# Output halves taken from PSUM by ScalarE and VectorE, GpSimd left with the adds, and another rule for when value steps are issued

**Profile.** The page is one execution under the profiler, slowest core; times in us unless marked ns, Lnnn a source line. Parts: engine busy times, 40 slices in busy tenths (PEclk is TensorE's granted clock), DMA queues, the critical chain, the costliest instruction groups (busy, mean ns, idle before and its releaser), DMA issues. The chain is left out here.

```text
span 3615.7 us, 54576 instructions
## 1 busy us (share of the span) xinstructions
PE 3524.2 (97%) x20584; PEld 2506.3 (69%) x20584; DVE 2101.8 (58%) x4033; ACT 1367.8 (38%) x2592; POOL 2093.0 (58%) x804
## 2 busy tenths in 40 slices
PE   8999999799999999999999999999986999999999
PEld 6888888455555555555555555555536999999999
DVE  4444444677777777777777777777733222222222
ACT  2111111246566656556655565566552000000000
POOL 1222211369999999999999999999980111111110
PEclk9999999789999999999999999999997999999999
DMA  4333333412202211220221122022005222222221
GB/s 149 104 101 101 109 107 92 95 36 65 59 20 65 71 34 44 65 65 13 69 67 42 37 65 65 24 60 65 19 16 161 88 70 93 70 93 70 86 76 53
DMA packets 275845, 251.86 MB, mean 70 GB/s; under 512 B 58184, under 2 KB 212296, under 8 KB 275536
## 3 DMA queue, kind: packets, MB, share of 16 engines
q1 hardware_dynamic: 267344, 248.94, 24.0%
q10 hardware_dynamic: 8320, 0.52, 0.2%
HBM read 151.88 MB, written 96.47 MB: 69 GB/s over the span
## 5 line engine op out<-in xcount | busy, mean ns | idle before, releaser
L856 POOL TENSOR_TENSOR p_probs<-p_probs 128x2048 f32<-128x2048 f32 (+3 forms) x474 | 1753.4, 3708 | 175.9 <-PE p_o L975 84.0
L1032 DVE TENSOR_REDUCE p_mx<-p_sm 128x1 f32<-128x512 f32 (+3 forms) x2240 | 1387.6, 668 | 395.6 <-PE p_sm L934 242.3
L888 ACT ACTIVATE p_probs<-p_st 128x512 f32<-128x512 f32 (+1 forms) x2240 | 1161.9, 588 | 678.0 <-PE p_sum L975 274.4
L934 PE MATMUL p_sm<-p_k_st,p_q_st 96*128 96x512 f32 x1536 | 603.1, 419 | 4.1 <-DVE p_mx L1032 1.4
L958 PE MATMUL p_st<-p_q_st,p_k_st 98*128 98x512 f32 x1536 | 602.5, 430 | 3.0 <-ACT p_probs L888 2.4
L975 PE MATMUL p_o<-p_probs,p_v_st 128*32 128x512 f32 (+3 forms) x5120 | 572.9, 537 | 0.0
L1211 POOL TENSOR_TENSOR p_res<-p_x,p_bias 128x1024 f32<-128x1024 f32 x32 | 76.7, 2397 | 748.3 <-DMA out_dram<-p_res 700.3
L958 PEld LDWEIGHTS p_st<-p_q_st,p_k_st 98*128 98x128 f32 x1536 | 284.3, 191 | 281.4 <-ACT p_probs L888 207.4
L934 PEld LDWEIGHTS p_sm<-p_k_st,p_q_st 96*128 96x128 f32 x1536 | 288.2, 192 | 153.0 <-DVE p_mx L1032 84.2
L220 POOL TENSOR_TENSOR p_rot<-p_by_cos,p_by_sin 128x1280 f32<-128x1280 f32 x32 | 94.7, 2961 | 482.2 <-DVE p_by_sin L363 482.2
L93 PE MATMUL p_qkv<-p_w_hi,p_xt_hi 128*128 128x512 f32 x768 | 309.4, 403 | 2.5 <-DVE p_xt_lo L349 2.5
(11 more groups left out here) (125 smaller groups left out, 4053.4 us busy)
## 6 DMA issues: line engine op xcount, KB each, us to landing
p_q_st<-q_halves SPq DMA_DIRECT2D x192, 256.0 KB, 4.5
p_x<-in_L_attn_hidden_states SPq DMA_DIRECT2D x64, 512.0 KB, 4.5
q_halves<-p_f_hi SPq DMA_DIRECT2D x32, 512.0 KB, 3.3
q_halves<-p_f_lo SPq DMA_DIRECT2D x32, 512.0 KB, 4.1
o_halves<-p_o_hi SPq DMA_DIRECT2D x64, 256.0 KB, 2.2
o_halves<-p_o_lo SPq DMA_DIRECT2D x64, 256.0 KB, 2.1
p_o_hi<-o_halves SPq DMA_DIRECT2D x32, 512.0 KB, 4.2
p_o_lo<-o_halves SPq DMA_DIRECT2D x32, 512.0 KB, 5.3
```

What stands on the lines that cost most here:

```text
L856: pool.tensor_tensor(total, total, probs[:, t % NP, :, q0:BANK], ALU.add).then_inc(add_ok, 1)
L888: act.activation(out, src, ACT.Exp, scale=SM_SCALE).then_inc(p_ok, 1)
L934: mm = pe.matmul(sm[:, at, :], queries(h0), k_st[u][0:MROW, x * BANK:(x + 1) * BANK], start=True, stop=True)
L1032: dve.tensor_reduce(out, src, AX.X, ALU.max).then_inc(piece_used, 1)
```

**Old kernel.**

| what | value |
|---|---|
| profiled execution, its own time | 3617.44 us |
| its span in the profile | 3615.7 us |
| TensorE, VectorE, ScalarE, GpSimd busy, whole span | 97%, 58%, 38%, 58% |
| VectorE and ScalarE busy in 1250 to 1500 us | 194.29 and 150.10 of 250 us |
| GpSimd per chunk: copy of the upper half, subtraction for the lower | 0.61 and 1.29 us |
| ScalarE's copy out of PSUM, 128x512 | 0.60 us |
| VectorE's product for a chunk, 128x512, an operand in PSUM | 0.69 us |
| value steps and unbroken runs of them on TensorE, 1500 to 1518.6 us | 8 in 6 runs |

**Computes.**

```python
xn = _layernorm(x)                       # x: (2, 2048, 1024)
# attention: 32 query heads, 8 key/value heads, head size 32, rotary positions
logits = jnp.einsum('bhqd,bhkd->bhqk', q, k) * scale
logits = jnp.where(causal[None, None], logits, jnp.finfo(logits.dtype).min)
attn = jax.nn.softmax(logits, axis=-1)
out = jnp.einsum('bhqk,bhkd->bhqd', attn, v)
out = out.transpose(0, 2, 1, 3).reshape(bsz, q_len, NH * HD) @ Wo.T
# ffn: base = xn @ W_base.T + b_base, plus the LoRA products of the two best of 8 experts
return x + out + ffn(xn)
```

**Modification.** ScalarE makes the upper half from the row-sum bank in PSUM, into which VectorE now writes its product; VectorE makes the lower half from the same bank. GpSimd loses both. The next chunk's row sums wait for the lower half. In the planner, a value step is chosen when at least two maxima banks and three logits banks wait to be read (before: three of both); at equal numbers maxima are now issued ahead of logits; and the cost of the mask product in a maxima bank is set lower.

```diff
@@ -621,7 +621,7 @@
             return [("exp", g, ENDS[t])] + ([("take", *chunk_before)] if j == 0 and g + c else [])
         added = [x for x in sums.adds if sums.added[x] == t]
         return ([("add", g, added[-1])] if added else []) + (
-            [("norm", *chunk_before)] if t == sums.chunk_sums[c][0] and g + c else [])
+            [("lower", *chunk_before)] if t == sums.chunk_sums[c][0] and g + c else [])
 
     def event(self):
 
@@ -648,11 +648,11 @@
         fed = {k: self.behind(k) for k in ("max", "logits")}
         feed = [k for k in fed if k in can]
         if "value" in can:
-            full = min(fed.values()) == RING
+            full = fed["max"] >= 2 and fed["logits"] == RING
             go_on = self.mode == "values" and all(fed[k] for k in feed)
             if full or go_on or not feed:
                 return "value"
-        return min(feed, key=lambda k: (fed[k], k == "max")) if feed else None
+        return min(feed, key=fed.get) if feed else None
 
     def run(self, kind, parts):
 
@@ -681,7 +681,7 @@
                 _, i, _, x = use
                 wide = BANK if use[0] == "whole" else (i % PER + 1) * P
                 heads = 1 if use[0] == "whole" else x
-                end = self.run(kind, [full(wide)] * heads + ([full(x * P)] if use[0] == "part" else []))
+                end = self.run(kind, [full(wide)] * heads + ([("full", max(62, 0.453 * x * P))] if use[0] == "part" else []))
                 self.finish(("found", g, n), end)
                 self.post("dve", ("bank", g, n), 150 + 1.045 * heads * wide + 145 * (n in LARGEST_AFTER), [("found", g, n)])
             self.orders["pe"].append(("max", g, n))
@@ -710,10 +710,10 @@
             if what == "weigh" and t in LAST:
                 self.post("act", ("take", g, c), 600, [("value", g, e)] + ([("norm", *divmod(n - 2, CH))] if n > 1 else []))
             if what == "sum" and t == sums_of(g).chunk_sums[c][-1]:
-                free = [("halves", *divmod(n - 2, CH))] if n > 1 else []
-                self.post("dve", ("norm", g, c), 2350, [("value", g, e), ("take", g, c)] + free)
-                self.post("pool", ("halves", g, c), 1900, [("norm", g, c)])
-                self.post("sp", ("store", g, c), 760, [("halves", g, c)])
+                self.post("dve", ("norm", g, c), 2350, [("value", g, e), ("take", g, c)])
+                self.post("act", ("upper", g, c), 600, [("norm", g, c)])
+                self.post("dve", ("lower", g, c), 690, [("upper", g, c)])
+                self.post("sp", ("store", g, c), 760, [("lower", g, c)])
             if e == NE - 1 and g + 2 < GROUPS:
                 for c in range(CH):
                     self.post("sp", ("load", g + 2, c), 4060, [("value", g, e) if c == 0 else ("load", g + 2, c - 1)])
@@ -741,7 +741,6 @@
         o_raw = s.sb("o_raw", [P, 2, BANK], F32)
         sum_t = s.sb("sum_t", [P, BANK], F32)
         recip_t = s.sb("recip_t", [P, BANK // HD], F32)
-        o_n = s.sb("o_n", [P, 2, BANK], F32)
         o_hi = s.sb("o_hi", [P, 2, BANK], F32R)
         o_lo = s.sb("o_lo", [P, 2, BANK], F32R)
         st = s.ps("st", [P, RING, BANK])
@@ -834,15 +833,6 @@
                 pool.wait_ge(set_ok, 2 + u)
                 pool.memset(k_st[u][MROW:KROWS, :].bitcast(F32), 1.0).then_inc(set_ok, 1)
 
-            def halves(g, c):
-                n = CH * g + c
-                wait_alone(pool, norm_ok, n + 1, waited)
-                wait_after_start(pool, o_out[c % 2], 32 * (CH // 2 * g + c // 2))
-                pool.tensor_copy(o_hi[:, c % 2, :], o_n[:, c % 2, :]).then_inc(oh_ok, 1)
-                pool.wait_ge(oh_ok, n + 1)
-                pool.tensor_tensor(o_lo[:, c % 2, :], o_n[:, c % 2, :], o_hi[:, c % 2, :].bitcast(F32),
-                                   ALU.subtract).then_inc(ol_ok, 1)
-
             def add(g, t):
 
                 sums = sums_of(g)
@@ -855,11 +845,8 @@
                     pool.wait_ge(add_ok, NA * g + sums.adds.index(t))
                 pool.tensor_tensor(total, total, probs[:, t % NP, :, q0:BANK], ALU.add).then_inc(add_ok, 1)
 
-            for kind, g, n in plan["pool"]:
-                if kind == "add":
-                    add(g, n)
-                else:
-                    halves(g, n)
+            for _, g, t in plan["pool"]:
+                add(g, t)
 
         @block.scalar
         def _(act):
@@ -893,8 +880,17 @@
                 act.wait_ge(v_ok, NE * g + sums_of(g).weighed(LAST[c]))
                 act.activation(o_raw[:, c % 2, :], o_ps[:], ACT.Copy).then_inc(o_left, 1)
 
+            def upper(g, c):
+
+                n = CH * g + c
+                act.wait_ge(norm_ok, n + 1)
+                wait_after_start(act, o_out[c % 2], 32 * (CH // 2 * g + c // 2))
+                act.activation(o_hi[:, c % 2, :], sum_ps[:], ACT.Copy).then_inc(oh_ok, 1)
+
             for kind, g, n in plan["act"]:
-                if kind == "exp":
+                if kind == "upper":
+                    upper(g, n)
+                elif kind == "exp":
                     exponential(g, n)
                 elif kind == "high":
                     take_high(g, n)
@@ -989,7 +985,7 @@
                 c, sums = STEPS[t][0], sums_of(g)
                 mine = sums.chunk_sums[c]
                 if t == mine[0]:
-                    wait_after_start(pe, norm_ok, CH * g + c)
+                    wait_after_start(pe, ol_ok, CH * g + c)
                 into = [k for k, step in enumerate(sums.adds) if sums.added[step] == t]
                 if into:
                     pe.wait_ge(add_ok, NA * g + into[-1] + 1)
@@ -1052,12 +1048,19 @@
                               recip_t[:].unsqueeze(2).broadcast_to([P, BANK // HD, HD])).then_inc(recip_ok, 1)
                 dve.wait_ge(recip_ok, 2 * n + 2)
                 dve.wait_ge(o_left, n + 1)
-                wait_after_start(dve, ol_ok, n - 1)
-                dve.tensor_tensor(o_n[:, c % 2, :], o_raw[:, c % 2, :], sum_ps[:], ALU.mult).then_inc(norm_ok, 1)
+                dve.tensor_tensor(sum_ps[:], o_raw[:, c % 2, :], sum_ps[:], ALU.mult).then_inc(norm_ok, 1)
+
+            def lower(g, c):
+
+                dve.wait_ge(oh_ok, CH * g + c + 1)
+                dve.tensor_tensor(o_lo[:, c % 2, :], sum_ps[:], o_hi[:, c % 2, :].bitcast(F32),
+                                  ALU.subtract).then_inc(ol_ok, 1)
 
             for kind, g, n in plan["dve"]:
                 if kind == "norm":
                     normalise(g, n)
+                elif kind == "lower":
+                    lower(g, n)
                 elif ORDER[n][0] == "turn":
                     low(g, n)
                 else:
```

**Forecast.** TensorE was taken to bound the attention, busy 249.4 of 250 us. A tenth fewer runs (17 us) and a tail gain under 1 us led to 3596 us, range 3565 to 3626.

**After the run.** The edit hardly moved the run time (+0.41%).

The kernel takes 3629.17 us after the change (median of seven runs, 3625.95 to 3632.61), against 3614.20 us for the kernel before in the same comparison: 15.0 us slower, a ratio of 1.0041 with a 95% interval of 1.0030 to 1.0051. The profiled execution took 3630.07 us, with a span of 3628.3 us.

What follows compares the result with a forecast made beforehand.

Steps and rivals of the forecast that it cites:

- the term to watch: TensorE in the attention: switching between full-height matmuls and value steps, about 600 runs at 0.29 us, 175 us.
- Its smallest term: In a run's 0.29 us on TensorE: 0.08 us for the last value step, 0.97 against 0.89 us.
- the 122 us taken off GpSimd: GpSimd's queue: 1.29 us and the 0.61 us copy per chunk, over 64 chunks; adds and row sums come earlier.
- The way to the other side: TensorE's order: weaker condition splits value-step pairs, a tenth more runs, 3632 us; chance 0.22 for slower by over 0.2%.
- Its other half: VectorE and ScalarE pushed into late banks, counted with the tenth more runs in the 3632 us; no separate size.
- the sign of the rule's effect: TensorE's value steps: less delay makes runs somewhat fewer or rare waits vanish; a tenth fewer runs are 17 us.

Runs made afterwards that it cites:

- the split pairs: Kernel before, with full-height work issued ahead of a run's second value step in 45 or 90 places: 3628.03 and 3643.96 us, against 3613.83 us.

**Why the prediction was wrong.**

The main cause of the 15 us is the new rule for value steps (the products of exponentials with the values, or with ones for the row sums, on 32 output rows a head). It takes one as soon as two maxima banks and three logits banks wait to be read. It broke TensorE's value steps into 572 unbroken runs where there had been 527, and a run costs TensorE about 0.33 us beyond its products. Three measurements show it. With the old rule put back alone the kernel took 3609.9 instead of 3629.2 us, with 531 runs. With the new order of issue but the halves still on GpSimd it took 3630.6 us, the same as the whole change. And when 45 further runs were made in the old order, with nothing else touched, 3613.8 us became 3628.0 us, and 3644.0 us with 90. Of the 15 us by which the attention grew between the two traces, 13 us are time at the edges of runs. The rule was taken back with the other planner changes in place; it was not timed alone in the kernel before.

What was right:

- That TensorE bounds the attention and that its products do not change: it is busy for 249.6 of 250 us after, and its products add up to 1752 and 1753 us.
- That the term to watch is the number of runs. The price was put at 0.29 us from 3 us of the timeline; the split pairs measured 0.32 and 0.33. Its smallest term was read against a run's first step of 0.89 us, where a step between steps takes 0.86. The number was put at about 600 from 19 us of trace; it was 527. That their product, 175 us, is so near the 172 us of the trace is luck: one error made up for the other.
- That the 122 us taken off GpSimd are not on the path by themselves, and that ScalarE and VectorE have room for the halves: in the new order the halves made no difference (3629.2 us with them moved, 3630.6 with them on GpSimd). In the old order, put in by hand, they cost 7 us, so the room is not free in every order.
- The way to the other side was named, pairs of value steps broken apart, at 3632 us for a tenth more runs. It is what happened: 45 of 527 is 9% more, and 3629 us. Its other half, VectorE and ScalarE pushed into late banks, is not seen: TensorE's other waits are 125 and 126 us.

The step that failed was the sign of the rule's effect: "buffers come free earlier, and the new rule issues value steps with less delay, so I expect runs to become somewhat fewer or TensorE's rare waits to vanish". The runs became more, 572 instead of 527, and the waits did not vanish: they are 125 and 126 us. They were not rare either; the prediction read "no idle time worth the name" from a busy share of 249.4 in 250 us, which hides them.

Why the runs became more stands in the planner, which fixes the order. Run from the text of each kernel, it shows on its own clock what ended each run of value steps. The next step's exponentials were not there yet at 367 ends before, at 478 after, and at 381 after with the old rule put back. The next step's add on GpSimd was late at 60, 15 and 16 ends. A kind of bank had run out at 96, 77 and 129. So GpSimd's relief does reach the plan, but it does not make runs fewer: with the halves alone moved, late adds end only 16 runs, and yet there are 542 runs instead of 527, because 415 end for want of exponentials. The rule then goes to value steps earlier and finds fewer of them ready. It adds runs in each of three settings of the planner: from 527 to 589 alone, from 542 to 604 with the halves moved, from 531 to 572 with the rest as changed. The orders with 542, 589 and 604 runs were planned only, not timed. On the chip, GpSimd's adds start when exponentials are there, and its idle time for them went from 24 to 164 us in 1500 us.

The planner does not see the loss. On its own clock TensorE's work ends at 2001 us with the old rule and at 1992 us with the new one, the rest as changed; measured, the old rule is 19 us faster. It is told a price of 88 ns for each change of kind, 0.18 us for a run's two changes, where the traces show 0.33 us. For 41 runs that is some 6 us of the 29 us by which plan and measurement disagree; the rest is not explained. How the planner would choose with the measured price was not tried.

What stays open is the size of the other waits in an order, 122 to 144 us here. The lower cost of the mask product alone, put into the planner of the kernel before, gave the fewest runs of all, 500, and still took 3627.8 us: 19 us more of other waits outweighed 10 us less of crossings. What in that order causes them was not isolated; about half of the 19 us lie ahead of matmuls for maxima.

**What to carry to other kernels.**

Where an engine that sets the time alternates between two kinds of work, count the crossings and price one from start to start; the busy share hides them. A rule that starts the other kind sooner to keep it from waiting can make its batches smaller, as it did here, so test such a rule by the number of batches before and after, and by the waits of that same engine. Before taking work off a nearly full neighbour, look in the trace for a wait of the bounding engine on that neighbour; here TensorE's matmuls waited for GpSimd once, for 1.5 us. Where a planner fixes the order, measure the prices that it is given.

**What the runs showed of the hardware.**

The cost of going between the full-height matmuls (96 or 98 rows on 128 columns) and the value steps (four heads, each on 32 columns of the array) was larger than 3 us of the timeline had shown, and steady: 0.32 to 0.33 us for a run, there and back, in eight profiled executions of six orders with 500 to 617 runs. A little over a quarter of it (0.09 us) lies ahead of the run, the rest at its end and on the matmul behind it (0.11 and 0.10 us). It appears in no idle column: TensorE shows 249.0 to 249.6 busy us of 250 in all eight. The Trainium skill says on the page "TensorEngine Tiling (Array Packing)", under "Key Properties", that changing the tiling mode, and not only the tile, drains TensorE. The trace shows no drain as such, but it agrees that crossing costs and staying does not (0.88 us from a run's first value step to the next, 1.00 us from a single one to a full-height matmul), and adds the price. A crossing here also changes the number type, fp32r in the full-height matmuls and fp32 in the value steps; no run separates the two.
